# The expert stage of a Mamba and mixture-of-experts layer, from split bf16 products to plain fp32

**Trace summary.** One profiled execution on the slowest core, in us unless ns is written; L12 is line 12 of the kernel. 1 busy time (PEld: TensorE's weight loads), 2 busy tenths in 40 slices (PEclk: granted clock), 3 DMA queues, 4 the chain that ended last, 5 costly groups with the idle time before them and its releaser, 6 DMA issues.

```text
span 414.9 us, 4417 instructions; the slowest of 8 cores (402.6 to 414.9 us)
## 1 busy us (share of the span) xinstructions
PE 309.9 (75%) x1455; PEld 246.3 (59%) x1455; DVE 354.2 (85%) x403; ACT 219.9 (53%) x494; POOL 287.8 (69%) x164
## 2 busy tenths in 40 slices
PE   3759553996559494994379869696919699989895
PEld 3546422885435373883257748565718588867674
DVE  1757999788889999999999999999999997835573
ACT  3338936971666295320777871686316280643471
POOL 4100569499999699686679999989966592651053
PEclk9989765899676878698669969959768989999999
DMA  7932505903023041202021240112110200000010
GB/s 199 320 137 56 152 0 153 209 4 102 0 102 97 7 101 30 76 0 101 0 101 37 67 154 2 51 51 101 47 56 15 75 0 0 3 0 2 0 40 27
DMA packets 9441, 27.74 MB, mean 67 GB/s; under 512 B 1157, under 2 KB 3592, under 8 KB 8842
## 3 DMA queue, kind: packets, MB, share of 16 engines
q1 hardware_dynamic: 9414, 27.45, 22.0%
q10 hardware_dynamic: 4, 0.00, 0.0%
HBM read 26.79 MB, written 0.66 MB: 66 GB/s over the span
## 4 chain that ended last, share of the span: by engine, by line
DVE 49%; PE 16%; issue 14%; POOL 10%; DMA 5%; ACT 5%; SPq 1%; DVEq 0%; POOLq 0%
DVE decay_ps L1365 12%; DVE h L1365 11%; POOL h L570 5%; DMA in_w_sb<-in_w_dram 5%; PE y_ps L1060 4%; POOL h L582 3%; PE decay_ps L1158 2%; DVE xi L1352 2%; PE work_ps L1120 2%; DVE entry_part L1482 2%; PE work_ps L1074 2%; DVE sp_e L1393 2%; DVE imp_sb L1553 2%; PE decay_ps L1017 1%; DVE h L1378 1%
## 5 line engine op out<-in xcount | busy, mean ns | idle before, releaser
L570 POOL TENSOR_TENSOR h<-u,bc_all 128x1024 f32<-128x1024 f32 x64 | 155.4, 2444 | 54.9 <-DMA bc_all<-bc_scratch 37.5
L1060 PE MATMUL y_ps<-h,ident 128*128 128x256 f32 x512 | 138.6, 426 | 16.8 <-POOL h L582 10.1
L799 ACT ACTIVATE decay_ps<-dt,neg_a 128x255 f32<-128x255 f32 x256 | 106.1, 461 | 59.9 <-DVE h L1365 57.0
L1060 PEld LDWEIGHTS y_ps<-h,ident 128*128 128x128 f32 x512 | 109.9, 219 | 37.8 <-POOL h L582 11.1
L582 POOL TENSOR_TENSOR h<-h,bc_all 128x1024 f32<-128x1024 f32 x32 | 78.5, 2452 | 23.6 <-DVE h L1365 23.6
L1365 DVE TENSOR_TENSOR_SCAN decay_ps<-decay_ps,h 128x1024 f32<-128x1024 f32 x32 | 73.0, 2281 | 3.8 <-POOL h L570 3.1
L1365 DVE TENSOR_TENSOR_SCAN h<-decay_ps,h 128x1024 f32<-128x1024 f32 x32 | 73.0, 2280 | 2.0 <-POOL h L570 1.9
L1378 DVE TENSOR_TENSOR h<-decay_ps,bc_all 128x1024 f32<-128x1024 f32 x32 | 39.2, 1224 | 2.1
L1120 PE MATMUL work_ps<-h_part,in_w_sb 128*128 128x256 bf16 x192 | 25.5, 291 | 14.2 <-DVE h_part L1507 9.4
L1029 PE MATMUL work_ps<-xi,xproj_sb 128*128 128x256 f32 (+1 forms) x64 | 21.6, 491 | 16.8 <-ACT xi L711 16.8
L1017 PE MATMUL work_ps<-h_t,in_w_sb 128*128 128x256 f32 x112 | 27.9, 400 | 6.6 <-ACT z L719 5.5
(11 more groups left out here) (197 smaller groups left out, 466.1 us busy)
## 6 DMA issues: line engine op xcount, KB each, us to landing
bc_all<-bc_scratch SPq DMA_DIRECT2D x32, 512.0 KB, 4.0
in_w_sb<-in_w_dram SPq DMA_DIRECT2D x2, 1024.0 KB, 14.6
h<-idx_row_dram SPq DMA_DIRECT2D x1, 1024.0 KB, 12.4
h<-wmod_dram SPq DMA_DIRECT2D x1, 1024.0 KB, 17.3
out_w_sb<-out_w_dram SPq DMA_DIRECT2D x1, 1024.0 KB
xproj_sb<-xproj_dram SPq DMA_DIRECT2D x1, 640.0 KB, 12.8
x_buf<-x_dram SPq DMA_DIRECT2D x2, 256.0 KB, 6.5
h<-wmod_dram SPq DMA_DIRECT2D x1, 512.0 KB, 6.1
```

The lines of the kernel that those rows point to most:

```text
L570: pool.tensor_tensor(states(s), u[d][:, j:j + 1, :].broadcast_to([P, SQ, T]), b_all[:, q % 2], ALU.mult).then_inc(w_done, 1)
L799: last = act.activation(decay_ps[:, k % 2, i, lo:hi], dt[d][:, j, lo:hi], ACT.Exp, scale=neg_a[:, d, j, SQ * q + i:SQ * q + i + 1])
L1060: last = pe.matmul(y_ps[:, j, :], ident[:], states(s)[:, i, :], start=False, stop=(q == NQ - 1 and i == SQ - 1), skip_group_check=True)
```

**Starting point.**

| | before |
|---|---|
| time, median of 3 runs | 417.51 us (413.36 to 417.62) |
| span of the profiled execution, slowest core | 414.9 us (cores: 402.6 to 414.9) |
| PE (TensorE products) busy | 309.9 us, 75% |
| DVE (VectorE) busy | 354.2 us, 85% |
| ACT (ScalarE) busy | 219.9 us, 53% |
| POOL (GpSimd) busy | 287.8 us, 69% |
| chain of waits, by engine | DVE 49%, PE 16%, issue 14%, POOL 10%, DMA 5%, ACT 5% |
| scans, L1365, 128x1024 | 64 of 2.28 us |
| times C on DVE, L1378, 128x1024 | 32 of 1.22 us |
| state products on POOL, L570 | 64 of 2.44 us |
| split of the tokens, L1507, first sequence | 0.76 and 2.53 us |
| granted TensorE clock, 40 to 357 us / after 357 us | 0.77 to 0.85 / 1.00 |

**Computes.**

```python
x = x + ga * attn(layernorm(x) * (1 + ca) + sa)      # attn: two Mamba scans (16 states), one per direction
h = layernorm(x) * (1 + cb) + sb
x = x + gb * ffn(h)

def ffn(x, gate_w, W, atoms, expert_atom_weights, importance, mask_idx):     # xt: tokens x 256
    logits = jnp.clip(xt @ gate_w.T, -50.0, 50.0)                 # 8 experts
    top_w, top_idx = jax.lax.top_k(logits, 2)
    rw = jax.nn.softmax(top_w, axis=-1)
    weighted = (softmax(expert_atom_weights) @ atoms) * jax.nn.sigmoid(importance)   # 8 x 2048
    rows, cols = mask_idx // H, mask_idx % H                      # 2048 entries of a 256 x 256 matrix
    vals = jnp.einsum('tk,tks->ts', rw, weighted[top_idx])
    contrib = jax.ops.segment_sum((xt[:, cols] * vals).T, rows, num_segments=H)
    return xt @ W.T + contrib.T
```

**Patch.** The one-hot matrices for columns and rows are fp32, the tokens and the entry products are no longer split, and `pick`, `value` and `ffn_out` are single fp32 products. The expert weights are kept as 128 rows (chunk, expert), transposed once, and spread over 16 chunks by one masked product; the gates are spread over all 16 chunks at once. The second sequence's `ffn_out` follows its values by one round, not by two.

```diff
-VALUES_AHEAD = 2
+VALUES_AHEAD = 1
-        row_pick = sb("row_pick", [P, NCH, D], BF16)
+        row_pick = sb("row_pick", [P, NCH, D])
-        col_pick = spent[:, 0:FB * NS // 2].bitcast(BF16).rearrange("p (f s) -> p f s", f=FB)
+        col_pick = spent.rearrange("p (f s) -> p f s", f=FB)
...
@@ GpSimd, behind the last step @@
             m = N_SEQ - 1
-            for t in range(TT):
-                for g in (range(4), range(4, 6))[t]:
-                    cut_products(0, g)
-                finish_factors(m, 0, t)
...
+            for which in range(2):
+                for t in range(TT):
+                    finish_factors(m, which, t)
...
@@ ScalarE, behind the last step @@
-            for g in range(PAIRS + 1):
-                cut_products(0, g)
...
-            for i in range(2):
-                cut_h2(m, i)
             gap(m)
             for g in range(PICKS_AHEAD):
                 copy_pick(m, g)
             copy_gate(m)
-            for g in range(PAIRS + 1):
-                cut_products(m, g)
-                if g % 2 and g - 1 + PICKS_AHEAD < PAIRS:
-                    copy_pick(m, g - 1 + PICKS_AHEAD)
-                    copy_pick(m, g + PICKS_AHEAD)
+            for g in range(PICKS_AHEAD, PAIRS):
+                copy_pick(m, g)
...
@@ TensorE: pick, value, ffn_out @@
                 for jj in range(2):
                     c = 2 * g + jj
                     for f in range(FB):
-                        for i in range(SPLIT):
-                            last = pe.matmul(halves(f"pick{g}", m)[:, jj, :], col_pick[:, f, c * P:(c + 1) * P],
-                                             h2_part[:, i, f, :], start=(f == 0 and i == 0),
-                                             stop=(f == FB - 1 and i == SPLIT - 1))
+                        last = pe.matmul(halves(f"pick{g}", m)[:, jj, :], col_pick[:, f, c * P:(c + 1) * P],
+                                         h2_t[m][:, f, :], start=(f == 0), stop=(f == FB - 1))
...
-                    last = pe.matmul(halves(f"value{g}", m)[:, jj, :], weighted_t[:, 2 * g + jj, :], gate_t[:],
+                    last = pe.matmul(halves(f"value{g}", m)[:, jj, :], weighted[:, 2 * g + jj, :], gate_t[:],
                                      start=True, stop=True)
...
-                        pe.wait_ge(cut_low, PAIRS * m + c // 2 + 1)
-                    for i in range(SPLIT):
-                        last = pe.matmul(out_bank(m, t), product_part[:, i, c, t * P:(t + 1) * P], row_pick[:, c, :],
-                                         start=False, stop=(c == NCH - 1 and i == SPLIT - 1), skip_group_check=True)
+                        was_read(pe, f"value{c // 2}", m)
+                    last = pe.matmul(out_bank(m, t), picked(c)[:, 0, t * P:(t + 1) * P], row_pick[:, c, :],
+                                     start=False, stop=(c == NCH - 1), skip_group_check=True)
...
@@ VectorE: weigh_gates, weigh_entries, back @@
-                chain(dve.tensor_tensor(gate[:, 0], hot[:, 0], hot[:, 1], ALU.add))
-                split(gate, gate_part)
...
+                spread = [P, TT, NCH, E]
+                dve.tensor_tensor(gates[:], hot[:, 0, :, None, :].broadcast_to(spread),
+                                  hot[:, 1, :, None, :].broadcast_to(spread), ALU.add).then_inc(gate_ready, 1)
...
             def weigh_entries():
...
-                split(entry, entry_part)
-                for i in range(SPLIT):
-
-                    dst = parts_of(weighted)[:, :, i]
-                    last = dve.tensor_copy(dst, entry_part[:, i, :, None, :].broadcast_to([P, NCH, SPLIT, E]))
-                last.then_inc(weights_made, 1)
+
+            def spread_entries():
+
+                made(dve, "turn_w", 0)
+                dve.wait_ge(consts_ready, 3)
+                spread = [P, NCH, P]
+                dve.tensor_tensor(weighted[:], bank("turn_w", 0)[:, None, 0:P].broadcast_to(spread),
+                                  own_chunk[:, :, None].broadcast_to(spread), ALU.mult).then_inc(bank_read_dve, 1)
...
-                if back_now(s, "rest") == 0:
-                    h2_rest(0, 0)
-                if back_now(s, "rest2") == 0:
-                    h2_rest(0, 1)
...
@@ VectorE, behind the last step @@
-                for g in (range(4), range(4, 6))[t]:
-                    product_rest(0, g)
                 finish_norm(m, 0, t)
-            for g in range(6, PAIRS):
-                product_rest(0, g)
...
+            for t in range(TT):
+                final(0, t)
             for g in range(PAIRS):
                 product(m, g)
-                if g:
-                    product_rest(m, g - 1)
-                if g < TT:
-                    final(0, g)
-            product_rest(m, PAIRS - 1)
```

More of the change, by code:

```diff
@@ L47 @@
 PAIRS = NCH // 2
-SPLIT = 3
 EPS = 1e-5
@@ L78 @@
 BACK_AT = dict(join=10, stats=11, factors=13, norm=13, turn=14, affine=15, attention=14, residual=16,
-               factors2=18, norm2=18, turn2=18, affine2=20, cut=20, rest=20, cut2=21, rest2=21, logits=19,
+               factors2=18, norm2=18, turn2=18, affine2=20, logits=19,
                gates=20, gap=23, gates2=24, pick=22, copy_pick=24, turn_gate=30, copy_gate=32, value=32,
@@ L132, in bank_uses @@
         if s == EXPERT_AT["turn_w"]:
-            uses += [(f"turn_w{i}", 0) for i in range(NCH // 4)]
+            uses.append(("turn_w", 0))
         for what, name in (("join", "join"), ("turn", "turn_r0"), ("attention", "attention"), ("turn2", "turn_r1"),
@@ L156 @@
 USE = {use: i for i, use in enumerate(USES)}
-BY_DVE = ("x0", "x1", "attention", "logits", "turn_e", "mix", "value", "out")
+BY_DVE = ("x0", "x1", "attention", "logits", "turn_e", "mix", "turn_w", "value", "out")
 def read_by_dve(use):
@@ L216, in build @@
         imp_sb = sb("imp_sb", [P, NCH, E])
-        entry = sb("entry", [P, 2, NCH, E])
-        entry_part = sb("entry_part", [P, SPLIT, NCH, E], BF16)
+        entry = sb("entry", [P, NCH, E])
+        own_chunk = sb("own_chunk", [P, NCH])
         weighted = sb("weighted", [P, NCH, P])
-        weighted_t = sb("weighted_t", [P, NCH, P], BF16)
         idx_i = sb("idx_i", [P, NCH], I32)
@@ L259, in build @@
         r_t = sb("r_t", [P, FB, T])
-        h2_part = sb("h2_part", [P, SPLIT, FB, T], BF16)
         h2_t = [sb(f"h2_t{m}", [P, FB, T]) for m in range(N_SEQ)]
@@ L272, in build @@
         soft = sb("soft", [P, 3, TT])
[L273 to L276, removed]
+        gates = sb("gates", [P, TT, NCH, E])
+        gate_t = sb("gate_t", [P, T])
         wmod_sb = h[:, STATE_BUFS // 2:].rearrange("p k s t -> p (k s t)")[:, 0:FB * 6 * D]\
@@ L287, in build @@
         spent = in_w_sb[:].rearrange("p d f o -> p (d f o)")
-        col_pick = spent[:, 0:FB * NS // 2].bitcast(BF16).rearrange("p (f s) -> p f s", f=FB)
-        product_part = h[:].rearrange("p k s t -> p (k s t)")[:, 0:SPLIT * NCH * T // 2].bitcast(BF16)\
-            .rearrange("p (i c t) -> p i c t", i=SPLIT, c=NCH)
+        col_pick = spent.rearrange("p (f s) -> p f s", f=FB)
         col_i = h[:].rearrange("p k s t -> p (k s t)")[:, 0:NS].bitcast(I32)
@@ L325, in build @@
         soft_dve = sem("soft_dve")
-        weights_made = sem("weights_made")
         cols_found = sem("cols_found")
@@ L368, in build @@
         gate_ready = sem("gate_ready")
[L369 to L373, removed]
         out_made = sem("out_made")
@@ L582, in times_c @@
                     pool.tensor_tensor(states(s), states(s), c_all[:, q % 2], ALU.mult).then_inc(pool_p_done, 1)
[L584 to L588, removed]
             def back(s):
@@ L610, in _ @@
             first_factors(0)
-            pool.memset(weighted[:], 0.0).then_inc(consts_ready, 1)
-            pool.memset(gates[:], 0.0).then_inc(consts_ready, 1)
+            pool.memset(own_chunk[:], 1.0).then_inc(pool_init, 1)
+            pool.wait_ge(pool_init, 2)
+            pool.affine_select(out=own_chunk[:], in_=own_chunk[:], compare_op=ALU.is_ge, fill=0.0, base=0,
+                               pattern=[[-E, NCH]], channel_multiplier=1).then_inc(pool_init, 1)
+            pool.wait_ge(pool_init, 3)
+            pool.affine_select(out=own_chunk[:], in_=own_chunk[:], compare_op=ALU.is_ge, fill=0.0, base=E - 1,
+                               pattern=[[E, NCH]], channel_multiplier=-1).then_inc(consts_ready, 1)
             pool.wait_ge(small_loaded, 16)
@@ L631, in _ @@
             m = N_SEQ - 1
-            for t in range(TT):
-                for g in (range(4), range(4, 6))[t]:
-                    cut_products(0, g)
-                finish_factors(m, 0, t)
-            for g in range(6, PAIRS):
-                cut_products(0, g)
-            for t in range(TT):
-                finish_factors(m, 1, t)
-            for g in range(PAIRS):
-                cut_products(m, g)
+            for which in range(2):
+                for t in range(TT):
+                    finish_factors(m, which, t)
         @block.scalar
@@ L652, in softmax_parts @@
```

(64 more changed lines are left out.)

**Effect.** Change in run time: +3.6%.

The changed kernel is slower: 431.85 us in the median of 6 runs, beside 419.95 us for the kernel before in its 6 runs. The ratio is 1.0359 (95% interval 1.0241 to 1.0476), about 15 us; it is higher than the quotient of the two medians because runs in which one die was held back are left out of it on both sides, so that two of the six of the changed kernel count.

A forecast was written before the change was run, and what follows sets the result against it. VectorE was taken to set the pace until the last scan, TensorE the end after it. TensorE's +19.9 us less VectorE's 12 were put as about +7, giving 424 us, range 414 to 431.

The forecast's parts named there:

- the gain before the last scan: Up to the last scan, where VectorE sets the pace: VectorE sheds about 15 us, of which 12 are counted.
- The cost behind the last scan: TensorE's fp32 products after the last scan: +6.5 us in value rounds, +4.3 up to the second sequence, +9.1 last loop; +19.9.
- The fp32 product: On TensorE at full clock: four fp32 products take 1.89 us, 0.47 each, as much as four bf16 ones.
- The four value rounds: Values and state sums up to the gating: 2.2 us each would become 3.8 with fp32 values, +6.5 us.
- the stretch up to the second sequence's first value: TensorE nearly always busy: output products add 4.0 us, four picks 2.0, less about 1.7 of gaps; +4.3 us.
- the last loop: From the second sequence's first value, 21.2 us: becomes 64 fp32 products at 0.473, 30.3 us, +9.1.
- The split of the expert weights: VectorE between two scans: the split leaves 16.8 us in which no scan runs, and the change removes it.
- The spread that came in its place: On VectorE: one product of 2048 columns replaces the split, about 2.5 us by twice the 1024-column product.
- The picks: Before the last scan: TensorE's heavier picks hold some steps back, so 12 of VectorE's 15 us are counted.
- The strongest way to the other side: Full 15 us come off, TensorE work before the last loop fits into gaps, only 9.1 stay: about 412 us; no own chance.

**Why the prediction was half right.**

The forecast was slower, 424 us and +7; measured were 431.85 us and a ratio of 1.0359, about +15 us, just above the range of 414 to 431. The main cause of the slowdown is the one that it named: fp32 products on TensorE behind the last scan. There the program takes 82.5 us on every core, where it took about 69.5. With the 32 output products of each sequence as single bf16 ones, their lower parts left out and nothing else altered, this stretch falls to 68.8 to 69.3 us on six of eight cores and the whole kernel to 0.9955 of the time before; with the picks as single bf16 ones, lower parts left out, to 74.3 us and 1.0014. The Trainium skill ("FP8 and Floating Point Precision", section "TensorE Precision Notes") says that true fp32 takes four passes of the array; the trace agrees with 0.43 us against 0.109, a ratio of 4.

The step that failed is the gain before the last scan. That the forecast came as near as it did is in part luck: it took the cost too large by 7 us and the gain too large by 12. Its own terms add up to 7.9 us, 19.9 less 12, and were put as 7.

- *The cost behind the last scan, forecast +19.9 us.* The mechanism was right, the size too large: it was +12.8 to +13. The fp32 product was taken as 1.89 us / 4 = 0.47, but a group of eight takes 3.62, so a further four cost 1.73, 0.43 each (1.31 for a further twelve bf16 ones, 0.109 each), and 0.16 of the 1.89 comes once for a group. The four value rounds, which no run altered alone, added 4.8 us (forecast 6.5), the stretch up to the second sequence's first value 1.9 (forecast 4.3: more of it hides in waits of the normalisation), the last loop 7.0 (forecast 9.1); what follows the last loop is 0.9 shorter.
- *The gain before it, forecast -12 us.* This step failed, and it decides the miss: the first value round started at 345.4 us against 345.2 on the slowest cores, and in the median of the eight cores the last scan came only 1.2 us nearer to the first (290.8 us instead of 292.0). Three things were wrong in it.
  - The split of the expert weights was priced at 16.8 us, read off the slowest core. On five of eight cores the same operations take 2.25 us. Only where GpSimd is multiplying at that moment does each short VectorE operation last as long as one of its products: most of them 2.3 us, alone 0.23 to 0.30. Nor is the long version lost time in full: GpSimd works ahead meanwhile. From scan 27 to scan 28 a core with the collision is 14.5 us behind one without (19.3 against 4.8), at scan 43 only 3.5 (80.4 against 76.9). In the kernel before, leaving two of the three parts out bought 1.0% of the time, some 4 us.
  - The spread that came in its place was priced by its duration, 2.5 us, and has it (2.26). What was not priced is where it stands: it frees a PSUM bank that TensorE needs a step earlier for the join (the projection of the scans' outputs back to 256 columns), and VectorE then waits for that join. Scan 44 comes 12.4 us after scan 43 instead of 4.5. Nearly 3 us of that are the join itself, 6.49 us at a granted clock of 0.56 behind TensorE's idle time, 3.62 at 1.00 before. With the spread four steps earlier the interval is 5.0 us, and the ratio is 1.0199 instead of 1.0359; about 3 us of this show on cores of like clock, and the rest is not shown to come from the wait.
  - The picks were expected to hold some steps back by about 3 us. They do not slow the scans, but leave TensorE behind at their end: on the two cores with a mean granted clock of 0.832 the first value came 7.7 and 8.2 us after the last scan, on the others 1.8 to 3.9, before 1.8 to 2.0. These two cores set the time of that run: their spans are 427.9 and 425.9 us, and the longest of the other six is 422.0, 7.1 us above the longest before. With bf16 picks the delay is 0.5 to 0.7 us on all cores, the lowest clock among them 0.847; whether it would also go at 0.832 no run shows. So some 6 us of the 13 hang on one pair of cores with a low clock, which the forecast did not have and whose cause stays open.
- *The strongest way to the other side, 412 us by hiding the fp32 work before the last loop.* It happened only in part: the stretch from the gating to the second sequence's first value grew by only 1.9 us, but the value rounds added 4.8 and the scans gave nothing back.

The sum by what was measured, on the slowest cores: -1.2 up to scan 27, -6.1 from there to scan 43, +7.9 to scan 44, -6.1 to the last scan, +5.7 to the first value round and +12.8 to the end, +13.0 us, the difference of the two spans (427.9 - 414.9).

**What to carry to other kernels.**

When an operation is priced from a trace, look at the same one on the other cores. Here it took 16.8 us on three cores and 2.25 on five: its length belonged to what it met, and 15 scans later only 3.5 us of the difference were left. A PSUM read that moves to another engine is priced by its place in that engine's program and by who needs the bank next: the read here took 2.26 us, and the next scan came 7.9 us later. And where TensorE is the last to finish, as behind the last scan here, three bf16 products (0.33 us) cost less than one fp32 product (0.43); where a single bf16 product was enough, as in the expert values of the kernel before, fp32 costs four times as much. A forecast for the slowest core also needs a term for that core's clock.

**What the runs showed of the hardware.**

Some cores are granted less than the full clock although their TensorE does not pause. In the changed kernel's profile, windows of core 2 and of core 0, TensorE alone; the columns are the stretch, its length and busy time with instructions, granted clock, DMA share and GB/s:

```profile
core 2 of [0, 1, 2, 3, 4, 5, 6, 7], span 427.9 us
...
200.00:229.00 29.00, 27.94 (x105) 0.81 0.23 73
320.00:337.00 17.00, 17.00 (x67) 0.81 0.06 19
```

```profile
core 0 of [0, 1, 2, 3, 4, 5, 6, 7], span 420.8 us
...
200.00:229.00 29.00, 24.26 (x107) 0.99 0.23 73
320.00:337.00 17.00, 16.45 (x77) 1.00 0.00 1
```

From 320 to 337 us core 2 is busy without a gap at 0.81, and its group of four fp32 products takes 2.27 us (1.89 on core 0). This is a level of its own and no mean of the two others: from 182 to 342 us the trace of core 2 has granted clocks of 0.50 and 0.81 and none of 1.00. Core 3, its neighbour, has the 0.81 too; the traces of the other six cores hold 0.50 and 1.00 alone. In each of the six runs of the changed kernel at least one pair of neighbouring cores (0 and 1, 2 and 3, 4 and 5 or 6 and 7) had a mean clock of at most 0.835, and one core of such a pair was the slowest of its run. Among the 34 runs of the four kernels of the experiments there is one such run, and among the 25 of the kernel before beside them there are three. No run here shows what chooses the pair, or whether the changed kernel brings it about. From about 345 us on every core of the changed kernel's profile has the full clock, and the last stretch is alike on all of them.
